# Two slot tables, the first of five full slots from three groups; the scales of pair 5 by ScalarE's root; group 0's rows scattered around that pair

**Profiler page.** How to read it: one execution, slowest core, us unless ns; L and a number is a source line. 1 busy time by engine, 2 the same in 40 slices (tenths; PEclk the granted TensorE clock), 3 DMA queues, 4 the chain that set the end, 5 groups by cost and what they waited for, 6 DMA issues and landing times.

```text
span 259.3 us, 6329 instructions
## 1 busy us (share of the span) xinstructions
PE 210.3 (81%) x1920; PEld 175.7 (68%) x1920; DVE 178.8 (69%) x517; ACT 133.9 (52%) x309; POOL 154.8 (60%) x164
## 2 busy tenths in 40 slices
PE   0859999899999999997999889783500599999991
PEld 0436668678887888796698778672300499999981
DVE  2778999997999798969746898988682223333320
ACT  1203287952544255764848474243423088788850
POOL 3249879028812883275406888687775246676762
PEclk9997999999999999999999999999555599999997
DMA  6599999999928992999100000021133323333100
GB/s 206 144 176 327 298 256 207 198 229 213 205 59 213 213 211 55 239 211 211 31 3 0 5 0 3 0 83 62 61 103 102 116 82 89 101 91 94 54 19 0
DMA packets 33712, 32.23 MB, mean 124 GB/s; under 512 B 6479, under 2 KB 30598, under 8 KB 33684
## 3 DMA queue, kind: packets, MB, share of 16 engines
q1 hardware_dynamic: 32180, 28.73, 49.7%
q0 software_dynamic: 1504, 3.16, 3.6%
HBM read 11.88 MB, written 20.46 MB: 125 GB/s over the span
## 4 chain that ended last, share of the span: by engine, by line
PE 51%; DVE 22%; issue 10%; POOL 6%; DMA 4%; ACT 3%; SPq 1%; POOLq 1%; DVEq 0%; ACTq 0%
PE bank L1397 44%; PE bank L1457 3%; DVE smax L986 2%; PE bank L1743 2%; POOL sorted_rows L521 2%; DVE d_lhs L1240 2%; DVE prob L990 2%; POOL h_scale L427 2%; DMA w_in<-in_L_attn_wv_w 1%; DVE srow L935 1%; DMA sorted_rows<-srow,dest 1%; DVE srow L1174 1%; POOL rot L433 1%; PE bank L1492 1%; ACT d_rhs L632 1%
## 5 line engine op out<-in xcount | busy, mean ns | idle before, releaser
L1397 PE MATMUL bank<-k_slot,q_part 128*128 128x256 f32 x128 | 36.2, 409 | 2.7 <-DVE k_slot L1112 2.7
L641 ACT ACTIVATE prob<-prob 128x512 f32<-128x512 f32 x32 | 20.2, 631 | 35.1 <-DVE prob L990 34.8
L615 POOL DMA_INDIRECT out<-v_blk,tile_token x23 | 22.8, 990 | 17.1 <-issue 11.5
L865 ACT ACTIVATE prob<-bank,b_t 128x128 f32<-128x128 f32 x92 | 26.1, 365 | 10.6 <-PE bank L1397 10.5
L1382 DVE TENSOR_TENSOR v_blk<-bank,yn_t_all 128x128 f32<-128x128 f32 x23 | 6.7, 292 | 31.6 <-PE bank L1397 31.6
L1397 PEld LDWEIGHTS bank<-k_slot,q_part 128*128 128x128 f32 x128 | 22.7, 197 | 6.1 <-issue 3.7
L986 DVE TENSOR_REDUCE smax<-bank 128x8 f32<-128x512 f32 x32 | 24.5, 766 | 2.9 <-PE bank L1397 2.7
L1397 PEld LDWEIGHTS bank<-v_blk,prob_t 128*64 128x64 f32 x512 | 21.7, 137 | 6.3 <-issue 4.4
L1397 PE MATMUL bank<-w_sb,prob 128*128 x184 | 25.0, 279 | 0.6 <-ACT prob L865 0.6
L1397 PE MATMUL bank<-v_blk,prob_t 128*64 128x18 f32 x512 | 23.3, 213 | 1.0 <-ACT prob_t L632 1.0
L632 ACT ACTIVATE prob_t<-bank 128x512 f32<-128x512 f32 x32 | 17.4, 595 | 12.1 <-PE bank L1457 12.0
(11 more groups left out here) (199 smaller groups left out, 512.0 us busy)
## 6 DMA issues: line engine op xcount, KB each, us to landing
sorted_rows<-zeros SPq DMA_DIRECT2D x8, 2056.0 KB, 22.3
yn_t_all<-sorted_rows SPq DMA_DIRECT2D x23, 128.5 KB, 2.1
w_sb<-in_L_ffn_W SPq DMA_DIRECT2D x1, 2048.0 KB, 10.1
ctx_tok<-in_ctx SPq DMA_DIRECT2D x4, 256.0 KB, 3.5
ctx_v<-in_ctx SPq DMA_DIRECT2D x2, 512.0 KB, 8.9
xall<-in_x SPq DMA_DIRECT2D x1, 768.0 KB, 5.5
cst<-constants SPq DMA_DIRECT2D x1, 581.0 KB, 4.7
ctx_t_all<-in_L_ffn_b SPq DMA_DIRECT2D x1, 512.0 KB, 3.8
```

The lines of the kernel that those rows point to most:

```text
L615: pool.indirect_dma_start(out_rows, bass.IndirectOffsetOnAxis(ap=tile_token[:, s:s + 1], axis=0), f_out[:, s, :], None, bounds_check=TOK - ...
L641: nc.scalar.activation(prob[:, i % 4], prob[:, i % 4], ACT.Exp, scale=HD ** -0.5).then_inc(exped, 1)
L865: o = nc.scalar.activation(f_hid[:, s, f], bank[s % 2][:, f], ACT.Gelu, bias=b1_t[:, bass.ds(e * FC + c, 1)])
L1397: mm = lambda o, a, b, start=True, stop=True: T.matmul(o, a, b, start=start, stop=stop, skip_group_check=True)
```

**Starting point.**

| what | before |
|---|---|
| median of 3 runs | 263.11 us (262.03 to 265.13) |
| the profiled execution's own time | 261.15 us |
| its span | 259.3 us |
| busy: PE, DVE, ACT, POOL | 210.3, 178.8, 133.9, 154.8 us |
| stretch 176 to 191 us: PE busy, granted clock | 5.47 us, 0.66 |
| stretch 191 to 204 us: PE, DVE, POOL busy, granted clock | 0.29, 4.48, 6.44 us, 0.50 |
| stretch 206.5 to 259 us: PE busy, granted clock | 46.54 us, 0.96 |

**Task.**

```python
x = x + attn(layernorm(x))
x = x + xattn(layernorm(x), ctx, ctx)      # h is normalised per head: (h - mean) / sqrt(var + eps)
z = layernorm(x)
logits = z @ gate_W + gate_b
top1 = argmax(logits, axis=-1)
for e in range(8):
    mask = (top1 == e)
    h = gelu((z * mask) @ W1[e] + b1[e])
    out = out + (h @ W2[e] + b2[e]) * mask
x = x + out
```

**Modification.** GpSimd's scatters of the last group count on a semaphore of their own (`rows_late`). VectorE works out two tables. The first has five slots that are full of rows of groups 0 to 2 (the counts without group 3 come from one more matmul in `ranks`); the second has the other 18 slots, and starts each expert behind the rows that the first one used. SyncE reads the first five slots after 12 scatters, the others after the second table and all 16; the engines wait for the second table at slot 5. The scales of pair 5 go from GpSimd's power to ScalarE's root and VectorE's reciprocal, and GpSimd scatters group 0 before and after `add_heads` of pair 5. The statistics of pair 5 (`z_stats`) go behind those sums of the last two pairs, which get tiles of their own (`last_mv`, `last_var`); `turn_rows` of pair 7 writes another bank (`last_zt_b`); the matmuls of the attention's gates go by halves of 64 tokens; TensorE does seven matmuls of 512 columns, whose result nobody reads, before it waits for the table.

```diff
             sp.wait_ge(slot_at_ready, 1)
             early = [sp.value_load(slot_at[0:1, i:i + 1], min_val=0, max_val=E * REGION - P) for i in range(3)]
-            sp.wait_ge(rows_out, 16 * TILES)
+            sp.wait_ge(rows_out, 16 * (TILES - G))
             for i in range(SLOTS):
+                if i == FULL_SLOTS:
+                    sp.wait_ge(slot_at_ready, 2)
+                    sp.wait_ge(rows_late, 16 * G)
                 s = i % ROWS_HELD
                 at = early[i] if i < len(early) else sp.value_load(slot_at[0:1, i:i + 1], min_val=0, max_val=E * REGION - P)
                 reach(sp, y_ready, i - ROWS_HELD + 1)
...
                     t += g * G
                     pool.indirect_dma_start(sorted_rows, bass.IndirectOffsetOnAxis(ap=dest[:, t:t + 1], axis=0),
...
-                                            oob_is_err=False).then_inc(rows_out, 16)
+                                            oob_is_err=False).then_inc(rows_out if g < GROUPS - 1 else rows_late, 16)
             def pair(p, pp, last=False):
+                if last:
+                    scatter(0, (0, 1))
                 if there(p - 2):
                     add_heads(p - 2, pp, p - 1, p - 1)
-                if there(p - 1) and not last:
+                if there(p - 1) and p < PAIRS - 2:
                     pool.wait_ge(h_var_ready, p)
                     root(h_scale[:, 1 - pp], h_var[:, 1 - pp], PH).then_inc(h_scale_ready, 1)
                 if last:
-                    scatter(0, range(3))
+                    scatter(0, (2, 3))
+                    scatter(1, (0,))
+                    add_heads(PAIRS - 1, 1, PAIRS, PAIRS - 1)
                 if there(p - 2):
                     pool.wait_ge(z_var_ready, p - 1)
                     to = z_rstd[:, pp] if p < PAIRS - 2 else z_late[:, pp]
...
             pair(PAIRS - 1, 1, last=True)
-            add_heads(PAIRS - 1, 1, PAIRS, PAIRS - 1)
-            scatter(0, (3,))
-            for g in range(1, GROUPS):
+            scatter(1, (1, 2, 3))
+            for g in range(2, GROUPS):
                 scatter(g)
...
                         act.preload_act_table(ACT.Sqrt)
+                        act.wait_ge(h_var_ready, p - 1)
+                        nc.scalar.activation(h_root[:, 1], h_var[:, 1], ACT.Sqrt).then_inc(h_root_ready, 1)
                     if k == 1 and there(p - 1):
                         heads(p - 1, 1 - pp)
...
             z_normalise(p - 2)
-            z_normalise(p - 1)
-            act.wait_ge(z_var_ready, PAIRS)
-            nc.scalar.activation(z_root[:], z_var[:], ACT.Sqrt).then_inc(z_root_ready, 1)
             turned_rows(p)
             turned_rows(q)
+            act.wait_ge(z_var_ready, PAIRS)
+            nc.scalar.activation(z_root[:], last_var[:], ACT.Sqrt).then_inc(z_root_ready, 1)
             act.preload_act_table(ACT.Gelu)
+            z_normalise(p - 1)
             z_normalise(p)
             z_normalise(q)
...
+                if p == PAIRS - 1:
+                    dve.wait_ge(h_root_ready, 1)
+                    V.reciprocal(h_scale[:, 1], h_root[:, 1]).then_inc(h_scale_ready, 1)
                 if there(p - 2):
                     group_norm(p - 2, pp)
...
             p, q = PAIRS - 2, PAIRS - 1
             scales(q, 1)
-            z_stats(p - 1, 1)
-            dve.wait_ge(h_root_ready, 2)
+            place(1)
+            dve.wait_ge(h_root_ready, 3)
             V.reciprocal(h_scale[:], h_root[:]).then_inc(h_scale_ready, 2)
             group_norm(q, 1)
             group_norm(p, 0)
             dve.wait_ge(h_norm_ready, PAIRS)
             V.tensor_tensor(h_out[:, 0], h_norm[:, 0], nw4[:].unsqueeze(1).to_broadcast([P, 2, D]), ALU.mult).then_inc(h_out_late, 1)
-            place(1)
             dve.wait_ge(h_out_late, 1)
             V.tensor_tensor(srow[:, 2 * p:2 * p + 2, D:2 * D], xall[:, 2 * p:2 * p + 2], h_out[:, 0], ALU.add).then_inc(x2_late, 1)
-            z_shift(p - 1, p)
+            z_stats(p - 1, 1)
             vz.begin()
             dve.wait_ge(x2_late, 1)
             for k in range(G):
...
                     dve.wait_ge(x2_ready, PAIRS - 1)
                 n = vz.add(V.bn_stats(z_stat[:, k // 2, k % 2], x2(p, k)))
             vz.wait(dve, p, n)
-            dve.wait_ge(z_move_ready, 2)
             for k in range(G):
-                n = vz.add(V.bn_aggr(z_mv[:, k // 2, k % 2], z_stat[:, k // 2, k % 2]))
+                n = vz.add(V.bn_aggr(last_mv[:, k // 2, k % 2], z_stat[:, k // 2, k % 2]))
             vz.wait(dve, p, n)
-            V.tensor_scalar(z_var[:], z_mv[:, :, :, 1], LN_EPS, None, ALU.add).then_inc(z_var_ready, 2)
+            V.tensor_scalar(last_var[:], last_mv[:, :, :, 1], LN_EPS, None, ALU.add).then_inc(z_var_ready, 2)
+            z_shift(p - 1, p)
             route(2)
             dve.wait_ge(z_root_ready, 1)
             V.reciprocal(z_late[:, 2:4], z_root[:]).then_inc(z_rstd_ready, 2)
             place(2)
             z_shift(p, p + 2)
             route(3, source=last_logit_b)
-            place(GROUPS - 1)
-
+            place(3)
...
+            end_tile, start_tile = edge[:, 0], edge[:, 1]
+            wide = lambda ap, n: ap.unsqueeze(1).to_broadcast([P, n, E])
+
+            def edges():
+
+                step(V.tensor_tensor_scan(end_tile, const("ones")[:, 0:E], n_tiles[:], 0.0, ALU.mult, ALU.add))
+                step(V.tensor_tensor(start_tile, end_tile, n_tiles[:], ALU.subtract))
+
+            def slots_of(a, b, first_row):
+
+                n = b - a
...
+                vr.add(V.scalar_tensor_tensor(from_row[:], start_tile, -float(P), first_row, ALU.mult, ALU.add))
+                step(V.tensor_tensor(past[:, 0:n], nth.unsqueeze(2).to_broadcast([P, n, E]), wide(end_tile, n), ALU.is_ge))
+                step(V.tensor_reduce(e_of[:, a:b], past[:, 0:n], X, ALU.add))
...
+                step(V.tensor_reduce(slot_sum[:, 0, 0:n], past[:, 0:n], X, ALU.add))
...
+                V.scalar_tensor_tensor(slot_at[:, a:b], e_of[:, a:b], float(E), slot_sum[:, 1, 0:n], ALU.is_lt, ALU.mult).then_inc(slot_at_ready, 1)
+                V.tensor_scalar(e_of_i[:, a:b], e_of[:, a:b], float(E - 1), None, ALU.min).then_inc(e_ready, 1)
             dve.wait_ge(ranked, GROUPS + 1)
+            kept = total_b[:, E:2 * E].unsqueeze(2).to_broadcast([P, E, TILES - G])
+            step(V.tensor_tensor(full[:, :, 0:TILES - G], kept, const("thr")[:, 1:TILES - G + 1].unsqueeze(1).to_broadcast([P, E, TILES - G]), ALU.is_ge))
+            step(V.tensor_reduce(n_tiles[:], full[:, :, 0:TILES - G], X, ALU.add))
+            edges()
+            slots_of(0, FULL_SLOTS, const("e_region"))
+
             count = total_b[:, 0:E]
...
+            vr.add(V.tensor_scalar(edge_cut[:], edge[:], float(FULL_SLOTS), None, ALU.min))
+            step(V.tensor_tensor(full[:], count.unsqueeze(2).to_broadcast([P, E, TILES]),
+                                 const("thr").unsqueeze(1).to_broadcast([P, E, TILES]), ALU.is_gt))
...
             step(V.tensor_reduce(n_tiles[:], full[:], X, ALU.add))
...
+            step(V.tensor_tensor(n_tiles[:], n_tiles[:], used[:], ALU.subtract))
+            vr.add(V.scalar_tensor_tensor(base_row[:], used[:], float(P), const("e_region"), ALU.mult, ALU.add))
...
+            edges()
             dve.wait_ge(slot_at_ready, 1)
...
+            slots_of(FULL_SLOTS, SLOTS, base_row[:])
+            step(V.scalar_tensor_tensor(rows_left[:], start_tile, float(P), unused[:], ALU.mult, ALU.add))
+            step(V.tensor_tensor(its[:, 0:n], its[:, 0:n], wide(rows_left[:], n), ALU.mult))
+            dve.wait_ge(slot_at_ready, 2)
+            step(V.tensor_reduce(slot_sum[:, 1, 0:n], its[:, 0:n], X, ALU.add))
+            step(V.scalar_tensor_tensor(slot_sum[:, 0, 0:n], nth, -float(P), slot_sum[:, 1, 0:n], ALU.mult, ALU.add))
+            vr.add(V.tensor_scalar(valid[:, 0:FULL_SLOTS], e_of[:, 0:FULL_SLOTS], 0.0, 1.0, ALU.mult, ALU.add))
+            step(V.tensor_scalar(valid[:, FULL_SLOTS:SLOTS], slot_sum[:, 0, 0:n], const("row"), None, ALU.is_gt))
             V.tensor_scalar(nobody[:], valid[:], -float(NOBODY), float(NOBODY), ALU.mult, ALU.add).then_inc(valid_ready, 1)
...
-                    c = slice(t * P, (t + 1) * P)
-                    to = gates_b[:, 32 * t:32 * t + 32]
-                    mm(to, yn_t[:, c], g_t[:, 0], stop=False)
-                    o = mm(to, ctx_t[:, c], g_ctx[:], start=False)
+                    for source, w in ((yn_t, g_t[:, 0]), (ctx_t, g_ctx[:])):
+                        for b in range(2):
+                            rows = slice(S * b, S * b + S)
+                            c = slice(t * P + S * b, t * P + S * b + S)
+                            o = mm(gates_b[rows, 32 * t:32 * t + 32], source[:, c], w, start=source is yn_t, stop=source is ctx_t)
                 o.then_inc(gates_made, 1)
...
                 else:
                     pe.wait_ge(x2_ready, min(p + 1, PAIRS - 1))
-                reach(pe, zn_t_ready, p)
```

(80 more changed lines are left out.)

**Forecast.** GpSimd's queue of scatters was taken to bound the kernel between last routing and first expert slot. First slot earlier 5.3, clock 1.3 and gates 1.5 us sum to about 8 us, giving 255 us, from 252 to 259 us.

**After the run.** New time over old: 0.9688, so faster.

| kernel | median us (runs) | kernel before beside it | ratio, 95% interval |
|---|---|---|---|
| changed | 255.99 (4) | 264.12 (4) | 0.9688, 0.9606 to 0.9770 |
| changed, once more with more runs | 255.24 (6) | 262.72 (11) | 0.9756, 0.9709 to 0.9802 |

The kernel is faster, by 8.1 us in the first comparison and by 2.4%, about 6.4 us, in the second, which rests on more runs of the kernel before. The two intervals overlap. The ratios leave out disturbed runs of the kernel before, so they are not quite the quotients of the medians. The profiled execution's span went from 259.3 to 253.9 us, its own time from 261.15 to 255.75 us.

What follows compares the result with a forecast made beforehand.

Steps and rivals of the forecast that it cites:

- Scatters: Between last routing and first expert slot: waiting for 12 scatters instead of 16 takes off 5.1 us; last ranks 1 us earlier.
- Landing and read kept their length: Before the first expert slot: rows land 3.14 us after the scatter's start, as before; first rows in at about 197 us.
- VectorE becomes the limit at 199 us: Before the first slot: two tables take 9 us from about 190 us, so VectorE is free for it at 199 us.
- The term of 5.3 us: At the first expert slot: VectorE is free for it at 199 us, about 5.3 us earlier than before.
- Idle matmuls: Before the first two slots: seven end near 198 us, hold nothing up, and full clock saves about 1.3 us over both.
- No stall at slot 5: At slot 5: group 3's scatters and second table end near 200 us, slot wanted at 206 us or later; no added stall.
- Gates, 1.5 us: In the attention's gates: 16 records of 2.1 us become 32 of 1.4 us per group; 1.5 us over three TensorE-bound groups.

**Why the prediction was right in its sum and wrong in two of its terms.**

The prediction was 255 us, 8 us less, from 252 to 259 us. The time was 255.99 us, 8.1 us less, in the first comparison, and 255.24 us, about 6.4 us less by a ratio of 0.9756 (0.9709 to 0.9802), in the second, so the forecast of the gain was on the high side. That the first comparison meets it so closely is in part chance: the kernel before took 264.12 us there, in four runs, and 262.72 and 261.88 us in later comparisons of 11 and 23 runs.

The main cause of the gain is the one named: SyncE reads the first five slots after 12 scatters instead of 16, and the rest of the scatters run under the first slots' work. With that wait alone put back to all 16 the kernel took 259.9 us beside 261.88 us for the kernel before, a ratio of 0.9925 where the changed kernel has 0.9756: 1.7 of the 2.4 points. A part of this is clock: TensorE then stood idle for 5.13 us and did the first slot at half clock.

Point by point:

- *Scatters.* The prediction took off 5.1 us for four scatters fewer, and had the last ranks 1 us earlier. Right: the scatter that counts starts 6.1 us earlier. In the kernel before the twelfth starts at 193.00 us and the sixteenth at 198.29 us, which is 5.3 us; and the twelfth itself now starts at 192.17 us, 0.8 us earlier. The last destinations are earlier by as much (190.18 against 191.01 us), but the twelfth scatter doesn't wait for them.
- *Landing and read kept their length.* This step failed. The prediction carried 3.14 us from a scatter's start to its landing and 2.15 us of read over from the old schedule, to have the rows in at 197 us; by its own terms, 204.3 less 5.1 less 1 us, it would have been 198.2 us. The 3.14 us were the landing of the sixteenth scatter. The new wait is for the twelfth, and that one landed in 5.7 us in the kernel before, in 3.88 us in the changed one, and in other variants that wait for 12 in up to 5.08 us. The read took 3.44 us, because group 3's scatters now run beside it: with these held back until the second slot's rows were in, it took 2.15 us. The first two slots' transpositions came at 199.14 and 200.24 us, 4.6 and 4.1 us earlier than before.
- *VectorE becomes the limit at 199 us.* Failed as well: the two tables ended at 198.27 us, 8.1 us behind the destinations rather than 9 us, and VectorE then waited 1.29 us for the first slot's rows. The term of 5.3 us was nearly met for a wrong reason; it measured 4.7 us at VectorE's first copy for a slot (204.27 to 199.55 us) and 4.6 and 4.1 us at the transpositions.
- *Idle matmuls.* Right in kind: the seven matmuls whose result nobody reads ended at 197.67 us, the experts' first eight records took 1.06 us instead of 2.08 us, and the first down matmul, the second one of an expert, came 2.75 us behind the second slot's transposition instead of 3.91 us, 1.2 us by the two traces where 1.3 us were forecast. With them alone left out, the ratio to the kernel before was 0.9812 (0.9755 to 0.9869) instead of 0.9756; the intervals overlap, but three blocks of matmuls went at half clock in the trace.
- *No stall at slot 5.* Right: in the changed kernel its rows are in at 204.7 us, and TensorE wants them at 208.17 us. With group 3's scatters held back, so that they started at 199.26 instead of 193.44 us, TensorE waited 2.07 us there.
- *Gates, 1.5 us.* The size is close and the reason isn't. The prediction took 0.7 us in each of three groups and counted 1.5 us of the 2.1 us without saying why. One group's gates fell from 1.80 to 0.95 us, and the attention from 83.2 to 81.5 us. But at the start of the cross-attention the granted clock was then 0.50 where it was 1.00, and TensorE waited 1.21 us for VectorE there instead of 0.68 us. The gates by halves alone, on the kernel before, gave a ratio of 0.9954 (0.9919 to 0.9990), about 1.2 us. In one trace with the same gates the clock stayed at 1.00 there, and 2.2 us came in by the cross-attention's first variances instead of 1.1 us.

The terms thus measured 4.1 to 4.7, 1.2 and 1.2 us, 6.5 to 7.1 us in place of 8.1 us. The moves of pair 5's statistics and of pair 7's transposes were not run alone.

The parts don't add up singly. In the stretch from pair 5's variances to the end, the changed kernel gains 5.4 us; putting back the wait for 16 scatters costs 4.3 us of it, leaving the idle matmuls out 3.0 us, putting pair 5's scales and group 0's scatters back 3.1 us, 10.4 us in all. One thing joins them, the clock: the idle matmuls help only if the rows come soon behind them. In the changed kernel TensorE waited 1.48 us and went on at full clock; where the rows came 3.31 us after the idle matmuls (pair 5's scales and group 0's scatters put back) or 5.13 us (wait for all 16), the first slot went at half clock, 2.1 us for what else takes 1.06 us. The rest is in part the landing of the twelfth scatter, which took 4.47 us without the idle matmuls and 5.08 us with pair 5's scales and group 0's scatters put back, against 3.88 us. The Trainium skill, "TensorE: Matmul & The Clock Gate", Part 1, says that TensorE's clock goes to half speed, 1.2 GHz, when it has been idle and to full speed, 2.4 GHz, when it has been busy; behind the idle matmuls these traces agree, with granted clocks of 0.50 and 1.00 and those two durations.

**What to carry to other kernels.**

When a wait for a whole queue is split, look at the landing of the very transfer that will be waited for, and not at that of the last one: in the kernel before, the twelfth scatter took 5.7 us and the sixteenth 3.1 us. The 3.88 us of the changed kernel lie between, so neither could be carried over as it stood. The transfers that were behind the wait now run beside the reads in front: take the read's length from a stretch where both run, not from the old one (3.44 against 2.15 us). Idle matmuls that keep the clock have to last until the data comes: here they did with a wait of 1.48 us behind them, and not with 3.31 or 5.13 us, so a later delay of the data can cost its own length and the clock as well. And a stage that is made shorter may only wait longer at its end; look at what the next stage starts on, and at the granted clock there, before counting the gain.

**What the runs showed of the hardware that was not expected.**

- Halves of 64 columns of weights run in pairs, whose two records start 0.01 us apart: four records started every 0.12 us (61.46 to 61.57 us), two records of 128 columns every 0.22 us (60.76 to 60.98 us). The Trainium skill, "TensorEngine Tiling (Array Packing)", Key Properties, says that different tiles can load weights and multiply in parallel; the trace agrees, with 1.80 us falling to 0.95 us for the same products.
- A scatter's landing differs with its place among the 16. In the kernel before it rises from 3.3 us for the fourth to 6.2 us for the tenth and falls to 3.1 us for the sixteenth. The sixteenth landed in 3.08 to 3.14 us in the three kernels that wait for all 16, and the twelfth in 5.0 to 5.7 us there; the twelfth landed in 3.86 to 5.08 us in the seven traces of kernels that wait for 12. None of four things brought the twelfth down to 3.1 us when it alone was taken away: group 3's scatters (4.76 us without them), VectorE's second table (4.29 us), ScalarE's copies (4.53 us), the idle matmuls (4.47 us). The Trainium skill, "DMA: Bandwidth & Descriptors", Anatomy of one DMA, says that a transfer's semaphore goes up only once the target memory has confirmed its last byte. The trace agrees that there is such a time, 1.0 us for the sixteenth scatter of the kernel before and 2.9 us for the twelfth with group 3 held back; no run here shows what makes it longer.
- The granted clock can fall to 0.50 in a busy stretch. With pair 5's scales and group 0's scatters put back, it was 0.50 in 110 to 112 us of the attention, with TensorE busy for all of the 2.00 us; the one wait that the timeline marks between 103 and 110 us is 0.58 us, and the kernel before has the same wait (0.59 us) and stays at 1.00. What decides between the two is not shown.
